# The eight row picks of an image move from VectorE to GpSimd and ScalarE, and GpSimd folds eight weighed rows into two ahead of the pooling matmuls

## The edit

For images 0 to 13 the picks leave VectorE. One pick belongs to each of the chunks 23 to 30: GpSimd compares `iota` with the wanted position and multiplies the result by the table (two operations with a wait between them), and ScalarE, in the chunk after, copies the product onto itself with a sum along the row. A pick of GpSimd waits for ScalarE's sum of the pick before it, since both use the one tile `junk`. `choose_rows` and `choose_weights` of these images move from chunks 25 and 26 to 31 and 32, and the store of the row numbers from 26 to 32. Images 14 and 15 keep their picks on VectorE and their places. For all images GpSimd adds the eight weighed rows to two (three additions of 128 x 256) and TensorE multiplies two of them instead of eight.

```diff
+PICKED = 23
+ROWS = 31
...
+        def part_at(b, n):
+
+            if b >= B - 2 or n < 3:
+                return b * NG + PICK + n
+            return b * NG + ROWS + n - 7 if n >= 7 else None
+
+        def pick_at(b, k):
+
+            return b * NG + PICKED + k if b < B - 2 else None
...
                 for k in range(2 * part, 2 * part + 2):
                     ins = pool.tensor_scalar(G[:, k, :], G[:, k, :], rw[:, k:k + 1], 1.0, ALU.mult, ALU.mult)
+                settle(ins)
+                if part >= 2:
+                    q = 2 * part - 4
+                    ins = pool.tensor_tensor(G[:, q:q + 2, :], G[:, q:q + 2, :], G[:, q + 4:q + 6, :], ALU.add)
+                    settle(ins)
                 if part == 3:
-                    ins.then_inc(u_ready, 1)
+                    pool.tensor_tensor(G[:, 0:2, :], G[:, 0:2, :], G[:, 2:4, :], ALU.add).then_inc(u_ready, 1)
+
+            def pick_one(b, k):
+                pool.wait_ge(table_ready, b + 1)
+                pool.wait_ge(pick_taken, pos0(b * K + k))
+                settle(pool.tensor_scalar(junk[:, :], iota[:, :], posf[:, k:k + 1], 1.0, ALU.is_equal, ALU.mult))
+                pool.tensor_tensor(junk[:, :], junk[:, :], rtab[:, :], ALU.mult).then_inc(pick_ready, 1)
...
+                        if t == pick_at(b, k):
+                            pick_one(b, k)
...
+                for b in range(B):
+                    for k in range(K):
+                        if t - 1 == pick_at(b, k):
+                            act.wait_ge(pick_ready, b * K + k + 1)
+                            act.activation(junk[:, :], junk[:, :], ACT.Copy, accum_out=R_all[:, b, k:k + 1]).then_inc(pick_taken, 1)
...
             def choose_rows(b):
+                if b < B - 2:
+                    dve.wait_ge(pick_taken, K * (b + 1))
...
-                for n, part in enumerate(parts):
-                    b = at(t, PICK + n)
-                    if b is not None:
-                        part(b)
+                for b in range(B):
+                    for n, part in enumerate(parts):
+                        if t == part_at(b, n):
+                            part(b)
...
-                for k in range(K):
+                for k in range(2):
                     pe.matmul(GM[:, 256:256 + E], G[:, k, :], fold[:, :], start=(k == 0), stop=False)
```

More of the change, by code:

```diff
@@ L168, in build @@
         shift_ready = sem("shift_ready")
+        table_ready = sem("table_ready")
+        pick_ready = sem("pick_ready")
+        pick_taken = sem("pick_taken")
         e16_ready = sem("e16_ready")
@@ L292, in _ @@
                     store_tok(t)
[L293 to L296, removed]
+                for b in range(B - 1):
+                    if t == part_at(b, 8):
+                        sp.wait_ge(rows_ready, b + 1)
+                        sp.dma_start(rowd[b], R_all[:, b, :]).then_inc(rows_stored, 16)
                 for b in range(B):
@@ L698, in choose_table @@
                 settle(dve.tensor_tensor(rtab[:, :], ia[:, :], base[:, :, :].rearrange("p k a -> p (k a)"), ALU.add))
-                settle(dve.tensor_tensor(rtab[:, :], rtab[:, :], cidx[:, par, :], ALU.add))
+                dve.tensor_tensor(rtab[:, :], rtab[:, :], cidx[:, par, :], ALU.add).then_inc(table_ready, 1)
+                dve.wait_ge(table_ready, b + 1)
             def pick(b, k0):
```

## What the kernel has to compute

```python
x = x + conv(_ln_c(x))                 # y = (xf xf^T / N) xf, then w y
t = tokens(x)                          # (16, 16384, 128)
z = _ln_t(t)
probs = softmax(z @ gate_w.T + gate_b, axis=tokens)      # 64 experts
topv, topi = top_k(probs over the tokens, K=8)           # 8 tokens for each expert
gathered = take(z, topi)                                 # (16, 8, 64, 128)
pooled = einsum('bked,bke->bed', gathered, topv)         # the pooling
out = mlp of each expert on its pooled row (gelu)
outputs.at[topi].add(out * topv)
t = t + outputs
```

## Baseline

| | |
|---|---|
| time, median of 3 runs | 2698.66 us (2697.73 to 2699.65) |
| the profiled execution's own time | 2700.55 us |
| its span | 2698.7 us |
| TensorE busy | 2160.4 us (80%) |
| VectorE busy | 2095.9 us (78%) |
| ScalarE busy | 1625.4 us (60%) |
| GpSimd busy | 1400.5 us (52%) |

### Its profile

One profiled execution on the slowest core, in us unless ns is written; L12 is line 12 of the kernel. 1 busy time (PEld: TensorE's weight loads), 2 busy tenths in 40 slices (PEclk: granted clock), 3 DMA queues, 4 the chain that ended last, 5 costly groups with the idle time before them and its releaser, 6 DMA issues.

```text
span 2698.7 us, 53906 instructions
## 1 busy us (share of the span) xinstructions
PE 2160.4 (80%) x16934; PEld 1840.4 (68%) x16934; DVE 2095.9 (78%) x6290; ACT 1625.4 (60%) x4712; POOL 1400.5 (52%) x4144
## 2 busy tenths in 40 slices
PE   8999999999999999999999999864625544544455
PEld 7888888878888788887887878643325434543444
DVE  6999999999999999999999999974515534553432
ACT  7888887888888888888888888532302212221221
POOL 3666767667676676766767667775021112111210
PEclk9999999999999999999999999986767767776777
DMA  4544545544455455444455445446769999999999
GB/s 169 177 157 157 165 159 163 162 160 157 160 162 162 160 157 163 161 161 160 159 165 161 157 160 162 163 151 208 270 231 409 412 404 404 404 405 405 392 404 407
DMA packets 212012, 614.15 MB, mean 228 GB/s; under 512 B 18704, under 2 KB 21072, under 8 KB 178832
## 3 DMA queue, kind: packets, MB, share of 16 engines
q1 hardware_dynamic: 186128, 459.68, 48.0%
q10 hardware_dynamic: 17408, 134.22, 12.1%
q0 software_dynamic: 8192, 16.79, 2.8%
HBM read 324.31 MB, written 286.33 MB: 226 GB/s over the span
## 4 chain that ended last, share of the span: by engine, by line
DVE 35%; PE 26%; DMA 21%; POOL 7%; issue 5%; ACT 4%; SPq 1%; DVEq 0%; POOLq 0%; ACTq 0%
DVE Y L647 10%; DMA Y<-row_scratch 8%; DVE st L654 7%; PE bank L888 6%; DVE st L639 6%; DMA out_dram<-Y 6%; PE bank L919 6%; DMA tok_scratch<-Y,RU_all 5%; DVE cidx L671 4%; PE bank L927 4%; PE bank L896 3%; DVE cand L669 3%; POOL F L418 3%; PE bank L904 3%; ACT F L514 2%
## 5 line engine op out<-in xcount | busy, mean ns | idle before, releaser
L418 POOL TENSOR_SCALAR F<-Y,pr 128x128 f32<-128x128 f32 x2048 | 722.7, 373 | 26.6 <-POOL pr L411 0.3
L514 ACT ACTIVATE F<-Y,pr 128x128 f32<-128x128 f32 x1984 | 608.2, 393 | 4.4 <-POOL pr L411 4.4
L647 DVE SCALAR_TENSOR_TENSOR Y<-bank,pr,Y 128x128 f32<-128x128 f32 x2048 | 571.2, 342 | 44.8 <-PE bank L888 31.8
L888 PE MATMUL bank<-BT,X 128*128 128x128 f32 x4096 | 531.3, 279 | 61.2 <-DVE Y L647 61.2
L1039 PE MATMUL bank<-ident,X 128*128 128x128 f32 x2048 | 299.2, 317 | 330.2 <-DVE Y L869 121.5
L888 PEld LDWEIGHTS bank<-BT,X 128*128 128x128 f32 x4096 | 488.9, 193 | 82.7 <-DVE Y L647 82.2
L1039 PEld LDWEIGHTS bank<-ident,X 128*128 128x128 f32 x2048 | 283.7, 167 | 345.9 <-DVE Y L869 125.0
L919 PE MATMUL bank<-F 128*128 128x128 f32 x4096 | 501.7, 276 | 1.1 <-ACT F L514 0.9
L606 ACT ACTIVATE Y<-bank 128x512 f32<-128x512 f32 x256 | 142.3, 599 | 596.6 <-PE bank L1039 379.4
L919 PEld LDWEIGHTS bank<-F 128*128 128x128 f32 x4096 | 477.4, 192 | 6.5 <-ACT F L514 3.8
L654 DVE BATCH_NORM_STATS2 st<-Y 128x6 f32<-128x256 f32 x1024 | 388.3, 421 | 9.9
(11 more groups left out here) (129 smaller groups left out, 1960.3 us busy)
## 6 DMA issues: line engine op xcount, KB each, us to landing
X<-in_x_dram SPq DMA_DIRECT2D x256, 512.0 KB, 4.2
tok_scratch<-Y SPq DMA_DIRECT2D x256, 512.0 KB, 2.8
X<-tok_scratch SPq DMA_DIRECT2D x64, 2048.0 KB, 17.9
out_dram<-Y ACTq DMA_DIRECT2D x64, 2048.0 KB, 14.7
X<-in_L_ffn_weight_dram SPq DMA_DIRECT2D x20, 1024.0 KB, 8.7
kept_scratch<-G SPq DMA_DIRECT2D x16, 512.0 KB, 4.0
Y<-in_L_ffn_weight_dram SPq DMA_DIRECT2D x8, 1024.0 KB, 11.7
Y<-kept_scratch SPq DMA_DIRECT2D x10, 512.0 KB, 28.1
```

The lines of the kernel that those rows point to most:

```text
L418: ins = pool.tensor_scalar(z2[:, (2 * a + h) % 3, i % 4, :], Y[:, a % RY, i, :], pr[:, a % RP, 8 + i:9 + i], 1.0, ALU.mult, ALU.mult)
L514: ins = act.activation(zT[:, w % 2, 4 * h + i, :], Y[:, w % RY, 4 * h + i, :], ACT.Copy, scale=pr[:, t % RP, 4 * h + i:4 * h + i + 1])
L647: ins = dve.scalar_tensor_tensor(tile, bank[h][:, (i % 4) * 128:(i % 4 + 1) * 128], pr[:, (a - 18) % RP, i:i + 1], tile, ALU.mult, ALU.add)
L888: ins = pe.matmul(bank[h][:, i * 128:(i + 1) * 128], X[:, a % RX, h, i * 128:(i + 1) * 128], BT[:, :], start=True, stop=True)
```

## Measured

The kernel now needs 1.5% more time.

The changed kernel takes 2739.21 us (median of 4 runs, 2738.08 to 2742.38) against 2699.15 us before (median of 4 runs): a ratio of 1.0149, 95% interval 1.0131 to 1.0166, slower by 40 us. The span of the profiled execution grows from 2698.7 to 2738.1 us.

A forecast was written before the change was run, and what follows sets the result against it. VectorE and TensorE were taken to bound the first stage in turn. About 4.5 us an image of gain nearly cancelled some 4.5 us of remaining GpSimd lateness, plus 2 us in the tail: 2703 us, range 2660 to 2738.

The forecast's parts named there:

- VectorE and TensorE bound the stage in turn: First stage: TensorE sets 6.48 us a chunk over plain chunks, VectorE 7.04 us over chunks with picks.
- the loss that GpSimd's lateness leaves: Pick chunks: of 7 us of lateness an image slack takes in 2 to 3; some 4.5 us remain.
- A gain of 4.5 us an image: First stage, per image: shorter pick chunks, moved choice of rows and weights, and less pooling together save about 4.5 us.
- 0.56 us in each of four chunks: Chunks with picks: a chunk falls from VectorE's 7.04 only to TensorE's 6.48 us, about 2.2 us an image.
- 1 us from the moved choice of rows: Choice of rows and weights: perhaps 2 us off two VectorE-bound chunks, about 1 us back beside the next image's border.
- 1.3 us of pooling: TensorE's pooling: falls from 1.73 us by six eighths, 1.3 us an image.
- 7 us of lateness: GpSimd's eight pick chunks: picks, gathering, weighing and adding make it an estimated 7 us late an image.
- The lengths of the late chunks: GpSimd, with its wait for ScalarE's seed: needs 7.2 to 8.9 us in five pick chunks, against 6.48.
- A pick was put at 0.8 us: GpSimd, per pick: two operations of about a scaling's 0.35 us, near 0.8 us with the wait between.
- GpSimd's lateness stays within the slack: Strongest way to the faster side: consumers' slack absorbs it, 3 us an image come off, 2657 us; faster 0.41.
- ScalarE was priced at 0.6 us a pick: ScalarE's part of each pick: 0.6 us by estimate, with ScalarE already busy 82 us of 100.
- The end, where the three additions stand in series for the last image: Single-image tail: the three additions come in series and cost 2 us.

## Looking back

### Why the prediction was wrong

The cause of the 40 us is GpSimd's own list. In eight of an image's sixteen chunks a pick of 1.35 us (0.72 of comparing, 0.46 of multiplying, the rest waits) is put on top of some 5.1 us that every chunk of GpSimd takes, and six of the eight also hold a gather of 1.04 us, or a weighing of 0.8, in two of them with additions of up to 1.5; those chunks last 6.8 to 8.7 us, 60.7 together where the kernel before took 55.7. Shown by taking GpSimd's two operations of a pick away, with the product made by VectorE into two tiles in turn and the rest of the change in place: 2661.1 us in place of 2739.2. With the picks left on GpSimd and only the additions taken out, half of the loss went (2719.3 us). Two waits of the changed kernel went with these operations and were not tested alone: GpSimd's until ScalarE has summed the pick before in their one tile, 0.7 us an image, and VectorE's until the last pick is summed, 2.8 us an image. How much of the loss passes through them is open.

- That VectorE and TensorE bound the stage in turn, at 7.04 and 6.48 us a chunk, was right, and VectorE did lose its work: its busy time fell by 33 us. Shorter chunks showed where GpSimd was not in the way: with the product back on VectorE six of the eight pick chunks were 5.6 to 6.9 us long.
- The step that failed is the loss that GpSimd's lateness leaves. A gain of 4.5 us an image (0.56 us in each of four chunks, 1 us from the moved choice of rows, 1.3 us of pooling) was set against 7 us of lateness, of which slack was to take in 2 to 3, so that some 4.5 us remained and the two nearly cancelled. Of that gain 3.1 us belonged to the eight pick chunks and 1.4 to the other eight. The other eight did better, 2.2 us. But the pick chunks, which by these terms were to grow by 1.4 us, grew by 4.9, from 55.7 to 60.7. An image took 2.7 us more, so that with the gain as it was put down the loss was 7.2 us and not 4.5. Over the thirteen images after the first the kernel lost 37 us, and 2703 fell short of 2739 by 36; the range ended at 2738.
- The picks alone cost more than had been put down for picks and additions together. With only GpSimd's two operations of a pick taken away an image took 109.1 us in place of 114.9: 5.8 us, although VectorE now made the products. Slack took in little of it: behind the eight long chunks GpSimd had one of 5.15 us, and VectorE then stood 2.1 to 3.0 us in each image before its choice of rows, until the last pick was summed. Of the four chunks that VectorE's picks had lengthened to 7 us only one became clearly shorter (6.32); two, which GpSimd's picks now filled, became longer (7.66 and 7.67).
- The lengths of the late chunks were forecast well, 7.2 to 8.9 us in five, where 7.2 to 8.7 came in six, but in part by luck. A pick was put at 0.8 us because both its operations were priced like a scaling of 128 x 128 (0.35 us). The comparison took 0.72, the product of two tiles 0.455, with the waits 1.35 in all. With picks 0.55 us too cheap the lengths could only come near because another part of a chunk was put too high; which one is not on record.
- The Trainium skill, in GPSIMD Engine Reference, section 4.1 (Engine selection), advises VectorE for elementwise work on a tile and puts GpSimd at about twice the time where there are two inputs. The trace agrees and goes further: 0.345 us on VectorE in one operation against 0.723 + 0.455 on GpSimd in two, 3.4 times as much.
- "GpSimd's lateness stays within the slack" was the way to the faster side, and it holds for a smaller load. With the additions put alone into the kernel before, two GpSimd chunks of 6.7 and 7.5 us were followed by two of 5.2 and 5.7, and the kernel took 2692.6 us, 0.27% less than before. With the changed kernel's additions taken out it took 2719.3. So the additions save 6.6 us without the picks and cost 20 with them, and the picks cost 20 without the additions and 47 with them: slack takes in a late chunk or two, not eight of 6.8 to 8.7 us in a row. In the first image, whose pick chunks hold no gather and no weighing, the change cost 0.2 us.
- ScalarE was priced at 0.6 us a pick; it took 0.49 and was not the pace. With its sums in place and only the product moved, its wait for GpSimd fell from 83 to 7 us in seven images.
- The end, where the three additions stand in series for the last image, was put at 2 us. Behind the thirteen images 2.0 us did come, but as a balance: with the additions taken out the same part became 4.0 us shorter than before, so the additions cost some 6 us there. That the number agrees is luck.

### What to carry to other kernels

Work moved to an engine with 30% idle time is not free: lay out that engine's list chunk by chunk, with its round trips, and compare the longest chunks, not the mean, with the pace of the bounding engine. Book gain and loss chunk by chunk, and let slack take in lateness only where shorter chunks behind the late ones can pay it back; late chunks in a row leave few of them. Price an operation by a row of the same operation and number of inputs; where there is none, bound it on both sides.

### What the runs showed of the hardware

- GpSimd's tensor-by-scalar on 128 x 128 f32 takes 0.370 us with two products and 0.723 us with a comparison and a product; the comparison alone takes 0.618 us, so it is the comparison that is dear.
- GpSimd's addition of two tiles takes 0.727 us for 128 x 256, its product of two tiles 0.455 us for 128 x 128: 2.1 ns for each element more in a row, if an addition and a product cost the same. The Trainium skill, in GPSIMD Engine Reference, section 3.1 (Elementwise — side-by-side cycle accounting), gives about 2.6 cycles an element for two inputs; at the 1.2 GHz of its section 1 that is, by estimate, 2.2 ns, and these rows agree.
- VectorE's masked product takes 0.345 + 0.084 us with a sum (in the kernel before). Without one (the product of a pick put back on VectorE, one a chunk) the mean is 0.397 us, but it mixes three sizes: 0.32 to 0.35 us in most chunks, 0.38 to 0.41 beside GpSimd's weighing, and 0.50 to 0.70 in the two chunks of an image where GpSimd's additions run beside it. In the first image, whose pick chunks hold neither, all eight took 0.33 to 0.35 us. Two picks in a row, and the addition that ran beside the second:

```profile
1114.10 0.34 DVE L738 SCALAR_TENSOR_TENSOR junk<-iota,posf,rtab 128x128 f32<-128x128 f32 x1
1120.71 0.57 DVE L738 SCALAR_TENSOR_TENSOR junk<-iota,posf,rtab 128x128 f32<-128x128 f32 x1
...
1120.40 0.73 POOL L465 TENSOR_TENSOR G<-G 128x256 f32<-128x256 f32 x1
```

- TensorE's wait cost more than its own length once. After waiting 2.14 us for ScalarE, four logit matmuls took 1.38 us in place of 1.08, and the granted clock was 0.62 over the 4.5 us from then on, between its levels of 0.50 (1.2 GHz) and 1.00 (2.4 GHz), where it had been 1.00. As GpSimd paced that chunk too (6.77 us), no run shows what it cost the kernel.
